# Stacked fp16 keys copied inside SBUF, without a DRAM scratch

## What was changed

The scratch in DRAM, its stores and its loads go. Each piece of the keys is copied from `k_parts` straight into `k_stack` by eight transfers: high or low part, two copies, two halves. A copy reads 64 partitions of one part and writes 16 partitions of the stack, every fourth row of a half, with four groups in each; the row order of the biases, the mask and the query weights on the host follows. `k_parts` exists twice, one for each batch of a pair, and VectorE waits before it writes there for the copies of the pair before. Rows are 1664 keys apart instead of 1601, so that all pieces start at multiples of 256 bytes. On SyncE each piece is copied as soon as its keys are there, and the context load of the second batch goes ahead of the three pieces.

```diff
@@ -37,9 +37,10 @@
 KCH = [(c * CH, min(CH, NKV - c * CH)) for c in range(-(-NKV // CH))]
 KBL = [(i * P, min(P, NKV - i * P)) for i in range(NB)]
 V_COPIES = 12
-K_COPIES = 4
+K_LOADS = 8
+ROW = 13 * P
+EDGE = 32
 K_PIECES = [(0, 0, CH), (1, CH, 2 * CH), (3, 2 * CH, NKV)]
-K_STORES = 2
 
 UNITS = len(KCH) + 4
 
@@ -109,11 +110,12 @@
             return stack.enter_context(nc.semaphore(name))
 
 
+        arena = sb("arena", [P, 14 * TOK])
+        k_parts1 = sb("k_parts1", [P, 2 * EDGE + 2 * ROW], F16)[:, 2 * EDGE:]
         WA = sb("WA", [P, WIDTHS[0]])
         WB = sb("WB", [P, WIDTHS[1]])
         X = sb("X", [P, TOK])
         AT = sb("AT", [P, TOK])
-        arena = sb("arena", [P, 14 * TOK])
         small = sb("small", [P, 1024])
         stat = [sb("stat0", [P, CH // 2]), sb("stat1", [P, CH // 4])]
         back = sb("back", [P, NC * SUBS[""] * P])
@@ -137,7 +139,7 @@
         def chunk(buf, c):
             return buf[:, c * CH:(c + 1) * CH]
 
-        used = [0]
+        used = [EDGE]
 
         def carve(cols):
             used[0] += cols
@@ -147,12 +149,13 @@
         def halves(cols):
             return carve(cols // 2).bitcast(F16)
 
-        ctx_sb = [carve(NKV)[0:CKV, :] for _ in range(2)]
-
-
-        k_parts = halves(2 * NKV).rearrange("p (a k) -> p a k", a=2)
+        ctx_sb = [carve(ROW)[0:CKV, 0:NKV] for _ in range(2)]
+
+
+        k_parts = [halves(2 * ROW).rearrange("p (a k) -> p a k", a=2),
+                   k_parts1.rearrange("p (a k) -> p a k", a=2)]
         k_stack0 = used[0]
-        k_stack = [halves(4 * NKV).rearrange("p (g k) -> p g k", g=4) for _ in range(2)]
+        k_stack = [halves(4 * ROW).rearrange("p (g k) -> p g k", g=4) for _ in range(2)]
         k_stack1 = used[0]
         v_sb = [carve(NB * PAIRS * 32).rearrange("p (n h m) -> p n h m", n=NB, h=PAIRS) for _ in range(2)]
 
@@ -187,7 +190,6 @@
         real_min = small[:, 452:453]
 
 
-        k_turn = nc.dram_tensor("k_turn", (2, 2, 2, 64, NKV), F16).ap()
 
         class Signals(dict):
 
@@ -198,8 +200,7 @@
 
         s = Signals()
         ctx_in = [sem("ctx_in0"), sem("ctx_in1")]
-        k_stored = [sem("k_stored0"), sem("k_stored1"), sem("k_stored2")]
-        k_stacked = [sem("k_stacked0"), sem("k_stacked1"), sem("k_stacked2")]
+        k_stacked = [[sem("k_stacked%d%d" % (u, piece)) for piece in range(3)] for u in range(2)]
         PE, V, A, G = nc.tensor, nc.vector, nc.scalar, nc.gpsimd
         eps = sb("eps", [P, 1])
         ps = PS
@@ -368,12 +369,12 @@
                                    start=True, stop=True)
             return mm
 
-        def dve_keys(dve, c, bank, stacked, high):
+        def dve_keys(dve, u, c, bank, stacked, high):
 
             k0, n = KCH[c]
-            hi, lo = k_parts[:, 0, k0:k0 + n], k_parts[:, 1, k0:k0 + n]
+            hi, lo = k_parts[u][:, 0, k0:k0 + n], k_parts[u][:, 1, k0:k0 + n]
             if stacked is not None and c < 3:
-                dve.wait_ge(k_stored[c], stacked)
+                dve.wait_ge(k_stacked[u][c], stacked)
             V.tensor_scalar(hi, ps[:, bank, 0:n], bias("x_bk"), None, ALU.add).then_inc(s["k_high"], 1)
             dve.wait_ge(s["k_high"], high)
             V.scalar_tensor_tensor(lo, ps[:, bank, 0:n], bias("x_bk"), hi, ALU.add, ALU.subtract)\
@@ -383,20 +384,15 @@
             k0, n = KCH[c]
             return V.tensor_scalar(gk_sb[:, k0:k0 + n], ps[:, c, 0:n], bias("x_bk"), None, ALU.add)
 
-        def store_keys(queue, u, piece):
+        def stack_keys(queue, u, piece):
+
             c, k0, k1 = K_PIECES[piece]
-
-            for half in range(2):
-                queue.dma_start(k_turn[u, half].rearrange("a p k -> p a k")[:, :, k0:k1],
-                                k_parts[64 * half:64 * half + 64, :, k0:k1]).then_inc(k_stored[piece], 16)
-
-        def stack_keys(queue, u, piece):
-            c, k0, k1 = K_PIECES[piece]
-            for half in range(2):
-                rows = k_turn[u, half].rearrange("a (x g) k -> (a x) g k", g=4)[:, :, k0:k1]
-                for c in range(2):
-                    at = 64 * half + 32 * c
-                    queue.dma_start(k_stack[u][at:at + 32, :, k0:k1], rows).then_inc(k_stacked[piece], 16)
+            for a in range(2):
+                for copy in range(2):
+                    for half in range(2):
+                        rows = k_stack[u][64 * half + 2 * copy + a:64 * half + 64:4, :, k0:k1]
+                        queue.dma_start(rows, k_parts[u][64 * half:64 * half + 64, a, k0:k1])\
+                            .then_inc(k_stacked[u][piece], 16)
 
         def pe_queries(c, g, bank):
             return PE.matmul(ps[:, bank, :], w("x_wq")[:, g * P:(g + 1) * P], chunk(AT, c), start=True, stop=True)
@@ -479,7 +475,7 @@
             if i == 0:
                 pe.wait_ge(s["q_ready"], b + 1)
             if i in (0, 4, 8):
-                pe.wait_ge(k_stacked[i // 4], 16 * K_COPIES * (b + 1))
+                pe.wait_ge(k_stacked[u][i // 4], 16 * K_LOADS * ((b - u) // 2 + 1))
             pe.wait_ge(s["exp_done"], n + 1)
             k0, rows = KBL[i]
             for g in range(4):
@@ -551,7 +547,7 @@
             bank = 6 + (n if isinstance(n, int) else t) % 2
             if keys:
                 b = 2 * j + 2 + u
-                dve_keys(dve, c, bank, 16 * K_STORES * b, 4 * b + c + 1)
+                dve_keys(dve, u, c, bank, 16 * K_LOADS * (j + 1), 4 * b + c + 1)
             else:
                 dve_values(u, c, bank).then_inc(s["turn_out"], 1)
 
@@ -754,20 +750,14 @@
             sp.dma_start(ctx_sb[1], ctx_t[1, :, :]).then_inc(ctx_in[1], 16)
             for piece, (c, k0, k1) in enumerate(K_PIECES):
                 sp.wait_ge(s["turn_out"], c + 1 + 2)
-                store_keys(nc.sync, 0, piece)
-            for piece in range(3):
-                sp.wait_ge(k_stored[piece], 16 * K_STORES)
                 stack_keys(nc.sync, 0, piece)
             first = WHERE["g_wq"][1]
             sp.dma_start(WB[:, 0:first], w_b[:, 0:first]).then_inc(s["wb_in"], 16)
             for piece, (c, k0, k1) in enumerate(K_PIECES):
                 sp.wait_ge(s["turn_out"], AHEAD - 4 + c + 1 + 2)
-                store_keys(nc.sync, 1, piece)
                 if piece == 0:
                     sp.wait_ge(s["turn_ps"], AHEAD - 4)
                     sp.dma_start(ctx_sb[0], ctx_t[2, :, :]).then_inc(ctx_in[0], 16)
-            for piece in range(3):
-                sp.wait_ge(k_stored[piece], 2 * 16 * K_STORES)
                 stack_keys(nc.sync, 1, piece)
             sp.dma_start(WB[:, first:], w_b[:, first:]).then_inc(s["wb_rest"], 16)
 
@@ -779,14 +769,11 @@
                 sp.wait_ge(s["turn_ps"], turn(j, 3) + 1)
                 load_context(2 * j + 3, 1)
                 for u in range(2):
-                    for piece, (c, k0, k1) in enumerate(K_PIECES):
-                        sp.wait_ge(s["turn_out"], turn(j, 4 + 4 * u + c) + 3)
-                        store_keys(nc.sync, u, piece)
                     if u == 1 and not last:
                         sp.wait_ge(s["turn_ps"], turn(j, 15) + 1)
                         load_context(2 * j + 4, 0)
-                    for piece in range(3):
-                        sp.wait_ge(k_stored[piece], 16 * K_STORES * (2 * j + 3 + u))
+                    for piece, (c, k0, k1) in enumerate(K_PIECES):
+                        sp.wait_ge(s["turn_out"], turn(j, 4 + 4 * u + c) + 3)
                         if piece == 0:
                             sp.wait_ge(s["score_ps"], NB * (2 * j + 1 + u))
                         stack_keys(nc.sync, u, piece)
@@ -1153,7 +1140,7 @@
                 dve_values(0, i - 8, 6 + i % 2).then_inc(s["turn_out"], 1)
             for i in range(12, AHEAD):
                 dve.wait_ge(s["turn_ps"], i + 1)
-                dve_keys(dve, i - 12, 6 + i % 2, 16 * K_STORES, i - 7)
+                dve_keys(dve, 1, i - 12, 6 + i % 2, None, i - 7)
             dve.wait_ge(s["first_set"], 3)
             dve_body(dve, 0, first=True)
             dve_body(dve, 1)
@@ -1408,13 +1395,13 @@
     for e in range(2):
         spread[:, e, head, e, np.arange(P)] = 1
     bih, bhh = f("bih").reshape(3, C), f("bhh").reshape(3, C)
-    stacked = np.stack([(np.arange(2)[:, None, None] * 64 + g * 16 + np.arange(16)[None, None, :]
-                         + np.zeros((2, 4, 16), np.int64)).reshape(P) for g in range(4)])
-    copies = np.arange(P) // 16 % 4
+    stacked = np.stack([(np.arange(2)[:, None, None] * 64 + g * 16 + np.arange(16)[None, :, None]
+                         + np.zeros((2, 16, 4), np.int64)).reshape(P) for g in range(4)])
+    copies, dims = np.arange(P) % 4, np.arange(P) // 4 % 16
     q_back = np.zeros((P, 4, P), np.float32)
     for g in range(4):
         for row in np.flatnonzero(copies % 2 == 0):
-            q_back[row, g, row // 64 * 64 + row % 16 * 4 + g] = 1
+            q_back[row, g, row // 64 * 64 + dims[row] * 4 + g] = 1
     cols = dict({"x_bq%d" % g: i["L0_xattn_bq"][stacked[g]] for g in range(4)},
```

(6 more changed lines are left out.)

## What the kernel has to compute

```python
def xattn(query, key_value, Wq, bq, Wk, bk, Wv, bv, Wo, bo):   # 32 batches, 64 queries, 1601 keys, 16 heads of 8
    q = (query @ Wq + bq).reshape(B, Nq, H, D).transpose(0, 2, 1, 3)
    k = (key_value @ Wk + bk).reshape(B, Nkv, H, D).transpose(0, 2, 1, 3)
    v = (key_value @ Wv + bv).reshape(B, Nkv, H, D).transpose(0, 2, 1, 3)
    attn = jnp.clip(jnp.einsum('bhqd,bhkd->bhqk', q, k) * scale, -CLAMP, CLAMP)
    attn = jax.nn.softmax(attn, axis=-1)
    attn = jnp.where(jnp.any(jnp.isnan(attn)), 1.0 / Nkv, attn)
    return jnp.einsum('bhqk,bhkd->bqhd', attn, v).reshape(B, Nq, Cq) @ Wo + bo

x = x + xattn(layernorm(x), ctx_768, ...)
x = x + gated_linear_attention_and_ffn(layernorm(x), ...)
x = x + slot_ffn(layernorm(x), ...)
```

## The kernel as it stood

| | |
|---|---|
| time, median of 3 | 959.58 us (947.78 to 960.59) |
| profiled execution | 953.09 us, span 951.3 us, mean granted TensorE clock 0.953 |
| busy: TensorE matmul, VectorE, ScalarE, GpSimd | 826.9, 506.4, 493.2, 91.9 us |
| from 200 to 600 us of the span (the loop) | TensorE busy 92.7 to 93.3% of each 100 us, DMA share 0.78 to 0.81 |
| chain that ended last | TensorE 71%, VectorE 19% |
| DMA queue of data | 88256 packets, 107.09 MB, 50.3% of 16 engines |
| stores to the scratch | x192, 128.0 and 144.2 KB, 2.9 to 3.0 us to landing |
| loads from the scratch | x384, 128.0 and 144.2 KB, 4.1 us to landing |
| longest wait of TensorE for a context | 7.6 us, in the first pair |

### One profiled run, no edit

How to read it: one execution, slowest core, us unless ns; L and a number is a source line. 1 busy time by engine, 2 the same in 40 slices (tenths; PEclk the granted TensorE clock), 3 DMA queues, 4 the chain that set the end, 5 groups by cost and what they waited for, 6 DMA issues and landing times.

```text
span 951.3 us, 35522 instructions
## 1 busy us (share of the span) xinstructions
PE 826.9 (87%) x15910; PEld 563.9 (59%) x15910; DVE 506.4 (53%) x812; ACT 493.2 (52%) x552; POOL 91.9 (10%) x70
## 2 busy tenths in 40 slices
PE   6799999999899989999999899969656669977977
PEld 2457677667577677677677576735212245456466
DVE  3765744544535535535445445247699663354564
ACT  2156677767667667677667677823300122241522
POOL 2000000000000000000000000000256420000000
PEclk9999999999999999999999999989797799997989
DMA  7588587887796895896887797301100000000001
GB/s 201 134 261 192 128 193 174 174 183 169 152 196 150 170 193 140 177 206 148 165 186 174 156 194 166 93 3 42 26 0 0 0 1 1 0 1 1 0 1 45
DMA packets 88400, 109.31 MB, mean 115 GB/s; under 512 B 10048, under 2 KB 83776, under 8 KB 88000
## 3 DMA queue, kind: packets, MB, share of 16 engines
q1 hardware_dynamic: 88256, 107.09, 50.3%
HBM read 78.20 MB, written 27.28 MB: 111 GB/s over the span
## 4 chain that ended last, share of the span: by engine, by line
PE 71%; DVE 19%; issue 6%; DMA 2%; ACT 1%; DVEq 0%; SPq 0%; ACTq 0%
PE PS L452 17%; PE PS L367 11%; PE PS L488 11%; PE PS L357 10%; DVE arena L1223 4%; PE PS L244 4%; DVE arena L1215 3%; DVE arena L377 2%; DVE arena L379 2%; PE PS L684 2%; PE PS L252 2%; DMA arena<-ctx_t 2%; PE PS L231 2%; PE PS L425 2%; PE PS L933 1%
## 5 line engine op out<-in xcount | busy, mean ns | idle before, releaser
L527 ACT ACTIVATE arena<-PS 128x1024 f32<-128x1024 f32 (+1 forms) x416 | 403.0, 1021 | 195.3 <-PE PS L488 195.1
L452 PE MATMUL PS<-arena 128*32 128x128 f32 x6656 | 234.9, 274 | 15.1 <-issue 15.1
L452 PEld LDWEIGHTS PS<-arena 128*32 128x32 f32 x6656 | 191.8, 110 | 62.0 <-issue 52.4
L415 DVE COPY arena<-PS 128x512 f32<-128x512 f32 (+1 forms) x128 | 74.1, 589 | 185.0 <-PE PS L367 185.0
L488 PE MATMUL PS<-arena 64*128 64x128 f16 (+1 forms) x3328 | 137.1, 220 | 10.2 <-issue 7.3
L488 PEld LDWEIGHTS PS<-arena 64*128 64x128 f16 (+1 forms) x3328 | 98.4, 97 | 53.4 <-issue 31.1
L377 DVE TENSOR_SCALAR arena<-PS,WA 128x512 f16<-128x512 f32 (+1 forms) x128 | 81.0, 633 | 92.2 <-PE PS L357 92.0
L367 PE MATMUL PS<-WA,arena 96*32 96x128 f32 (+1 forms) x3264 | 116.5, 277 | 7.7 <-issue 5.3
L357 PE MATMUL PS<-arena,WA 96*32 96x512 f32 (+1 forms) x1024 | 110.3, 523 | 11.2 <-DMA arena<-ctx_t 8.1
L367 PEld LDWEIGHTS PS<-WA,arena 96*32 96x32 f32 (+1 forms) x3264 | 84.3, 109 | 22.9 <-issue 7.2
L432 POOL TENSOR_TENSOR arena<-arena,WA 128x512 f16<-128x512 f32 x32 | 33.3, 1041 | 555.5 <-PE PS L452 528.6
(11 more groups left out here) (181 smaller groups left out, 702.9 us busy)
## 6 DMA issues: line engine op xcount, KB each, us to landing
arena<-k_turn SPq DMA_DIRECT2D x256, 128.0 KB, 4.1
arena<-ctx_t SPq DMA_DIRECT2D x32, 600.4 KB, 6.2
arena<-k_turn SPq DMA_DIRECT2D x128, 144.2 KB, 4.1
k_turn<-arena SPq DMA_DIRECT2D x128, 128.0 KB, 3.0
k_turn<-arena SPq DMA_DIRECT2D x64, 144.2 KB, 2.9
WB<-w_b SPq DMA_DIRECT2D x1, 3402.5 KB, 13.9
arena<-arena SPq DMA_DIRECT2D x12, 128.0 KB, 2.4
X<-x_t SPq DMA_DIRECT2D x1, 1024.0 KB, 8.8
```

The costliest lines, as they stand in the source:

```text
L415: return V.tensor_copy(v_sb[u][0:rows, 4 * g:4 * g + n, :, 0:16], ps[0:rows, bank, 0:n * P].rearrange("p (n h m) -> p n h m", n=n, h=PAIRS))
L452: mm = PE.matmul(ps[32 * c:32 * c + 32, 4 + u, r * P:(r + 1) * P], v_sb[u][0:rows, i, h, :], p_sb[buf][0:rows, h * P:(h + 1) * P], start=( ...
L527: A.activation(p_sb[P_RING[NB * u + i]][0:rows, :].rearrange("p (a n) -> p a n", a=2), ps[0:rows, 2 * par:2 * par + 2, :], ACT.Exp, scale= ...
```

## On the chip

Run time went up by 7.2%.

The changed kernel took 1024.0 us (median of 4, 1019.93 to 1027.51), against 956.19 us for the kernel before on the same chip (947.78 to 960.59). The ratio is 1.0719, with a 95% interval of 1.0625 to 1.0813: slower by 7%, on the other side of the forecast and outside its range. One run further down, of the kernel with the scratch kept and one piece per batch, fell into a slow state (1366.84 us at a mean granted clock of 0.555, against 0.89 to 0.90 in its other three) and is left out of its median and ratio.

The account below looks back on a forecast made before the run. TensorE was taken to bound the cross-attention loop, over 90% busy. From 957 us, 25 us for fewer instruction stalls and 3 to 4 us at the start left about 929 us; predicted 930 us, between 898 and 962.

Parts of the forecast that it names:

- the price of an issue: SyncE's queue: each copy of 64 rows takes 0.35 to 0.45 us to issue, 8 to 11 us per batch.
- The place in the order: SyncE in the attention loop: 8 to 11 us of issue per batch, set against the 18 us a batch takes.
- The way to the other side: Loop: slow or 0.65 us copies delay context loads by 2 us in 15 pairs, 987 us; slower by over 2% 0.08.
- Fewer bytes free the instruction fetch: Cross-attention loop: a quarter fewer bytes reduces TensorE's stalls for late instructions; 25 us gained of 57 us.
- The start: Program start: rest of the weights issued sooner, ahead of a context load TensorE awaits 7.6 us; gains 3 to 4 us.

## Afterwards

### Why the prediction was wrong

**Main cause.** The change raised the key transfers on SyncE's one queue from 18 to 24 per batch, and those between the two context loads of a pair from 12 to 24, since the stores that fell away had stood elsewhere. Each costs about 0.6 us to issue (median; 0.69 us in the mean), however many rows and bytes it moves. A batch took 16 to 20 us of issue, SyncE issued for 36.3 of 42.7 us of a pair, and the context load of the second batch stood behind 24 copies (19.42 us, against 8.45 us for the 12 loads before). TensorE waited 57.3 us for contexts from 200 to 600 us, 6.4 us each time in the mean, and ran at about half clock (0.50 and 0.54 in two windows of 5 us) behind it. It is shown from four sides: with the same bytes in 8 copies per batch (the eight-copy kernel) it took 935.2 us instead of 1024; with 24 copies of an eighth of the bytes, the rest left out, 1011 us in one run; with the scratch kept and its loads split so that a batch has 24 issues 1006 us; with one context load moved ahead of 8 of the 24 copies 972.6 us.

**The step that failed: the price of an issue.** The forecast took 0.35 to 0.45 us for a copy of 64 rows, 8 to 11 us per batch, from a context load of 96 rows that was issued in 0.36 us, where a load of 128 rows took 0.7 us, as if fewer rows cost less. Measured were 15.9 to 19.7 us for 24 copies, 0.66 to 0.82 us each. The median issue was 594 ns for 64 rows, against 599 ns for 128 rows before, and 594 ns again with 128 bytes to a row instead of 1024. In this kernel the issue of the keys went by the number of transfers. Of the 24 copies that took 19.42 us, four took 1.2 to 2.0 us each; what held them is not known. A context load still takes 0.33 us; why it is cheaper wasn't tested.

**The place in the order was not followed.** The forecast compared 8 to 11 us of issue with the 18 us of a batch. But the copies of the second batch can start only when the last scores have freed the buffer and the first context load, which waits for its own buffer, is issued, and the second context load follows them in the same queue. The circle is: 19.4 us of issue, 5.0 us from the second context load to its landing, and 16.9 us from the first keys of the second batch (363.32 us) to the next issue of a first context load (380.23 us), as soon as its buffer is free. With 1.4 us of gaps that makes 42.7 us, against 36.6 us for the pair before.

**The way to the other side** was named with the right mechanism, copies at 0.65 us each and context loads late behind them, but with 2 us for each wait it gave 987 us. The waits were 4.4 to 7.7 us, and the fall of the clock behind each was left out; the pair became 4.8 us longer, and measured were 1024 us.

**Fewer bytes free the instruction fetch: not as forecast.** The forecast took the "issue" waits of TensorE for instructions fetched late behind full DMA engines, and counted 25 us for their going. The bytes fell by a quarter as forecast and these waits from 25.6 to 2.5 us in 400 us. But TensorE may have been served while it stood for contexts. In the eight-copy kernel, which has a low mean DMA share (0.47 against 0.80) and no wait for a context in the loop, 18.5 us of these waits were left. With the scratch kept and one piece per batch they grew to 74.1 us, the data queue at 52.9% of the engines. With the scratch kept and its loads split, all its bytes were there and the waits were 5.6 us in 300 us, against 19.5 us. That supports the reading that they belong to bursts of queued transfers and not to the bytes. The late fetch itself shows in the traces: the profile has a DMA queue "instruction" with 127 transfers of 16 KB, and all 14 "issue" waits of over 0.6 us of the kernel before, and all 14 of the eight-copy kernel (200 to 600 us), ended 1.3 to 1.7 us after one of them landed. The stop from 311.57 to 313.65 us followed a landing at 312.08 us. Only about 8% of all moments lie so behind a landing. With one piece and the scratch it holds for 12 of 20, so the rest of those stops is open. The lower waits give the eight-copy kernel about 7 us in 400 us, which is less than the forecast had counted. They are a part of its gain of 17 us; where the rest comes from was not separated.

**The start** was priced by a wait that has nothing to do with it. The forecast counted 3 to 4 us for a context load behind the rest of the weights, for which it took TensorE to wait 7.6 us. That wait is the one for the very first context of the program, and the one behind the weights was 0.50 us (timeline of TensorE before):

```profile
7.57 5.74 PE L357 MATMUL PS<-arena,WA 96*32 96x512 f32 x32 [7.57 <-DMA arena<-ctx_t]
69.55 1.06 PE L357 MATMUL PS<-arena,WA 96*32 96x512 f32 x8 [0.50 <-DMA arena<-ctx_t]
```

So at most 0.5 us could be won. In the changed kernel TensorE waited 5.51 us there: the load was issued at 58.24 instead of 56.61 us and took 15.4 instead of 12.8 us to land. In the eight-copy kernel, with the weights issued at 47.37 instead of 54.16 us, that wait was gone.

**A page beside the measurement.** The Trainium skill's page "DMA: Bandwidth & Descriptors", section "Issuing engines are not separate DMA queues", says that starting DMAs from several engines saves only the sequencer time of starting them, "which is usually small relative to the DMA itself". The first half bears on this case, as that time is just what ran out; the second doesn't hold here: 0.59 us of issue stood against 2.4 us to landing, and as the transfers of this queue overlapped and its issues didn't, the 24 issues ahead of a context load set the pace.

### What to carry to other kernels

Before transfers are split, count them: their number times the mean issue time of this queue (0.69 us here, where the median is 0.594 us), against the period of the loop, and then follow the order in the queue to the next transfer that the bounding engine needs. A smaller share of the DMA engines bought nothing here, as that transfer stood behind 24 issues, while the same bytes in a third of the transfers turned 7% slower into 1.7% faster. And a burst can be too deep: with the scratch, four loads of 400.2 KB in a row did worse (1102 us) than twelve small ones (952 us), though which property of them does it was not told apart.

### What was not expected of the hardware

- The median issue time on SyncE hardly changed with the rows and bytes of the key transfers: 594 ns for 64 rows of 128 or 1024 bytes, 585 to 602 ns for 64 rows of 3202 bytes, 595 ns for the mix of 16 and 32 rows on the side of `k_stack`, 599 ns for 128 rows. Single issues reached 2.2 us, and in the mean 24 copies took 0.66 to 0.82 us each. The context loads of 96 rows were an exception: 0.33 us in the loop, 0.41 to 0.59 us for the three ahead of it in the kernel before.
- A copy inside SBUF of 64 KB landed in 2.4 to 2.7 us, one of 72.1 KB in 2.0 us, and one of 8 KB in 1.9 to 2.2 us (medians): up to there the bytes mattered little. The Trainium skill's page "DMA: Bandwidth & Descriptors", section "Anatomy of one DMA — SWDGE (gpsimd) path", gives a fixed part of about 2.0 us for transfers issued by GpSimd; these were issued by SyncE and agree with it.
- TensorE stopped for 4 to 6 us for no wait that the profile shows, in or just behind bursts with a DMA share of about 1, and the clock fell with it (0.67 in the 5 us around such a stop).
- Such waits mostly end 1.3 to 1.7 us after a 16 KB transfer of the queue "instruction" has landed: 14 of 14 in the kernel before, 14 of 14 with eight copies, 12 of 20 with the scratch and one piece per batch.
